# The last two chunks of a fused four-layer kernel: key norms, mixing weights and statistics change engine

## What was changed

All of it acts in `finish()`, but for two semaphores of the attention stage that become one. The rest:

- The Newton steps of the key norms leave DVE. DVE sums the squares and makes the first guess (`guess_of`), POOL runs two and a half Newton rounds in 13 dependent instructions (`key_root`), and DVE takes the reciprocal and scales the keys (`scaled_keys`). Three pieces (row 0, row 1, rows 2 and 3) replace two (row 0, rows 1 to 3). The keys and values of a row are waited for apart from its queries.
- POOL makes four scaled copies of the mixing weights (wk and wr times mu and nu) once. Pairs 0 to 2 multiply both neighbours by them on PE, twice the products, and have no nu part on ACT and no mu part on DVE. Pair 3 is mixed as before.
- The statistics of chunk 6's last norm are taken by DVE (`moments_of`) instead of ACT and POOL. The result of pairs 2 and 3 lies in another tile.
- One of the two last products of state and query goes from DVE to POOL, the norm of pair 3 from ACT to DVE, and the order on ACT is another.

```diff
...
-                    def scan_row(b):
-                        lo = (4, 6, 4, 6)[b]
+                    def key_value_row(b):
+                        pe.wait_ge(fin_turned, b + 1)
                         if b >= 2:
-                            pe.wait_ge(fin_kvq, 2 * b - 2)
-                        pe.wait_ge(fin_turned, BATCH if b else 1)
-                        for n, (a, z) in enumerate(((0, 512), (512, 768))):
-                            product(bank[lo + n][:, 0:z - a],
-                                    [(wide_b[:, k, b * P:b * P + P], wkvq[:, k, a:z]) for k in range(KD)]
-                                    ).then_inc(fin_kv_ps, 1)
+                            pe.wait_ge(fin_kvq, 2 * (b - 2) + 1)
+                        product(bank[KEY_BANK[b]][:],
+                                [(wide_b[:, k, b * P:b * P + P], wkvq[:, k, 0:512]) for k in range(KD)]
+                                ).then_inc(fin_kv_ps, 1)
+                    def query_row(b):
+                        if b:
+                            pe.wait_ge(fin_kvq, 2 * b)
+                        product(bank[5][:, 0:DIM],
+                                [(wide_b[:, k, b * P:b * P + P], wkvq[:, k, 512:768]) for k in range(KD)]
+                                ).then_inc(fin_kv_ps, 1)
...
                     def pair_products(g, n):
+                        rows = slice(2 * n, 2 * n + 2)
+                        keys, gates = pair_banks(g)[1:]
+                        mixw = t["mixw"]
+                        pe.wait_ge(pair_x3T_in, 2 * g + 2)
+                        if g:
+                            pe.wait_ge(pair_sig, g)
+                        else:
+                            pe.wait_ge(mixw_done, 4 * KD)
+                        for m in range(KD):
+                            ins = product(keys[:, m * DIM:m * DIM + DIM].rearrange("p (b n) -> p b n", b=2),
+                                          [(mixw[:, k, w, m * P:m * P + P], x3T[:, k, rows, 1 - w:P + 1 - w])
+                                           for w in range(2) for k in range(KD)])
+                        ins.then_inc(pair_dk, 1)
+                        if g:
+                            pe.wait_ge(pair_gated, g)
+                        for r in range(2):
+                            ins = product(gates[:, r * DIM:r * DIM + DIM],
+                                          [(x3T[:, k, 2 * n + r, 1 - w:P + 1 - w], mixw[:, k, 2 + w, :])
+                                           for w in range(2) for k in range(KD)])
+                        ins.then_inc(pair_dr, 1)
...
+                    key_value_row(0)
+                    query_row(0)
                     for b in range(1, BATCH):
                         turn_row(b)
                     for b in range(1, BATCH):
-                        scan_row(b)
+                        key_value_row(b)
+                        query_row(b)
...
                 def start():
...
+                    def last_parts(g, n):
+                        rows = slice(2 * n, 2 * n + 2)
+                        act.wait_ge(pair_x3T_in, 2 * g + 2)
+                        act.wait_ge(pair_dv, g - 1)
                         for dst, nu in ((wide_a, nu_k), (wide_b, nu_r)):
                             for k in range(KD):
                                 nc.scalar.activation(dst[:, k, n * DIM:n * DIM + DIM].rearrange("p (b n) -> p b n", b=2),
                                                      x3T[:, k, rows, 0:P], ACT.Copy,
-                                                     scale=nu[:, k:k + 1]).then_inc(pair_part, 1)
+                                                     scale=nu[:, k:k + 1]).then_inc(last_part, 1)
...
                     def mix_gates(g, n):
                         if g == 2:
-                            act.wait_ge(out_done, 16 * (LAST - 1 + 2))
+                            act.wait_ge(fin_sq, 2 * BATCH - 2)
                         act.wait_ge(pair_dr, g + 1)
-                        nc.scalar.activation(y4[:, 2 * n:2 * n + 2, :], pair_banks(g)[2][:].rearrange("p (b d) -> p b d", b=2),
+                        nc.scalar.activation(pair_result(t, g)[:, 2 * n:2 * n + 2, :], pair_banks(g)[2][:].rearrange("p (b d) -> p b d", b=2),
                                              ACT.Tanh, scale=0.5).then_inc(pair_sig, 1)
...
                     x2_rows(0, range(1))
...
+                    key_value_row(0)
                     x2_rows(1, range(1, BATCH))
                     for b in range(1, BATCH):
                         turned_row(b)
-                    kvq_row(1)
-                    state_tanh(0, 0)
-                    state_tanh(0, 1)
-                    kvq_row(2)
-                    kvq_row(3)
+                    query_row(0)
+                    key_value_row(1)
                     act.wait_ge(sq_done, (d + 1) * 2 * BATCH)
                     sqf = Sq[:].rearrange("p b d -> p (b d)")
                     nc.scalar.activation(tmpf[:, 0:half_cols], sqf, ACT.Tanh, scale=0.5).then_inc(sq_tanh, 1)
                     nc.scalar.activation(tmpf[:, half_cols:], sqf, ACT.Square).then_inc(sq_tanh, 1)
+                    query_row(1)
+                    state_tanh(0, 0)
+                    key_value_row(2)
+                    state_tanh(0, 1)
+                    query_row(2)
+                    key_value_row(3)
+                    query_row(3)
                     add_rows(0, x3, range(BATCH), ln3_steps, d * N_LN3 + 2)
                     add_squares(0, x3, range(BATCH))
                     state_tanh(1, 0)
...
                     state_tanh(3, 1)
                     act.wait_ge(fin_rs, 2)
                     scaled_rows(x3, range(0, 2), t["rstd3"], t["shift3"], pair_norm3)
-                    add_rows(2, y4, range(BATCH), pair_y4, 2)
                     gate_parts(slice(2, 3), 6)
                     turned_pair(2, 0)
-                    add_squares(2, y4, range(BATCH))
                     gate_parts(slice(3, 4), 8)
-                    act.wait_ge(fin_rs, 3)
-                    scaled_rows(y4, range(0, 2), t["rstd4"], t["shift4"], pair_out)
-                    scaled_rows(y4, range(2, 4), t["rstd4"], t["shift4"], pair_out)
                     key_acts(2, 0)
-                    act.wait_ge(rs4, LAST - 1 + 1)
-                    act.wait_ge(fin_sq, 2 * BATCH)
-                    scaled_rows(x3, range(2, 4), t["rstd3"], t["shift3"], pair_norm3, out=x1in)
                     mix_gates(2, 0)
                     turned_pair(3, 1)
+                    last_parts(3, 1)
                     key_acts(3, 1)
+                    act.wait_ge(rs4, LAST)
+                    scaled_rows(y4, range(0, 2), t["rstd2"], t["shift2"], pair_out)
                     mix_gates(3, 1)
-                    act.wait_ge(rs4, LAST - 1 + 2)
-                    scaled_rows(y4, range(0, 2), t["rstd4"], t["shift4"], pair_out)
+                    scaled_rows(y4, range(2, 4), t["rstd2"], t["shift2"], pair_out)
+                    act.wait_ge(rs4, LAST + 1)
+                    scaled_rows(t["x1res"], range(0, 2), t["rstd4"], t["shift4"], pair_out)
...
+                    def mix_weights():
+                        pool.wait_ge(prep, 6)
+                        pool.wait_ge(w12_ps, CHUNKS * KH)
+                        for k in range(KD):
+                            for w, (src, by) in enumerate(((wk, mu_k), (wk, nu_k), (wr, mu_r), (wr, nu_r))):
+                                nc.gpsimd.tensor_scalar(t["mixw"][:, k, w, :], src[:, k, :], by[:, k:k + 1], None,
+                                                        ALU.mult).then_inc(mixw_done, 1)
+                    def key_root(n, rows):
+                        x, y, z = (t[a][:, rows].rearrange("p b n -> p (b n)") for a in ("norm", "root", "newton"))
+                        steps = Steps(pool, norm_root, NORM_STEPS)
+                        steps.begin(n)
+                        pool.wait_ge(norm_guess, n + 1)
+                        for last in (False, False, True):
+                            w = x if last else y
+                            if last:
+                                steps.wait()
+                                steps.done(nc.gpsimd.tensor_tensor(x, x, y, ALU.mult))
+                            steps.wait()
+                            steps.done(nc.gpsimd.tensor_tensor(z, w, y, ALU.mult))
+                            if not last:
+                                steps.wait()
+                                steps.done(nc.gpsimd.tensor_tensor(z, z, x, ALU.mult))
+                            steps.wait()
+                            steps.done(nc.gpsimd.tensor_scalar(z, z, -0.5, 1.5, ALU.mult, ALU.add))
+                            steps.wait()
+                            steps.done(nc.gpsimd.tensor_tensor(w, w, z, ALU.mult))
+                        steps.wait()
+                        steps.done(nc.gpsimd.tensor_scalar(x, x, 1.0, 1e-6, ALU.mult, ALU.add))
+                        steps.end()
...
```

(129 more changed lines are left out.)

87 lines of the change are left out of this document (45 added, 42 removed).

## The computation

```python
def _L1_attn_ref(x, W_k, W_v, W_q):          # scan over the 4 batch rows, 32 blocks of 8x8 state
    def step(S, kvq):
        k_t, v_t, q_t = kvq
        k_norm = k_t / (jnp.linalg.norm(k_t, axis=-1, keepdims=True) + 1e-06)
        retrieved = jnp.einsum('bnij,bnj->bni', S, k_norm)
        delta = v_t - retrieved
        S_new = jnp.tanh(S + jnp.einsum('bni,bnj->bnij', delta, k_norm))
        Sq = jnp.einsum('bnij,bnj->bni', S_new, q_t).reshape(B_, n)
        return (S_new, Sq * jax.nn.silu(Sq))
    return jax.lax.scan(step, S0, (k, v, q))[1]

def _L1_ffn_ref(x, W_r, W_k, W_v, mu_r, mu_k):
    x_prev = jnp.concatenate([jnp.zeros((B, 1, C), x.dtype), x[:, :-1, :]], axis=1)
    xr = mu_r * x + (1.0 - mu_r) * x_prev
    xk = mu_k * x + (1.0 - mu_k) * x_prev
    r = jax.nn.sigmoid(jnp.einsum('btc,dc->btd', xr, W_r))
    k_act = jnp.square(jax.nn.relu(jnp.einsum('btc,dc->btd', xk, W_k)))
    return r * jnp.einsum('btc,dc->btd', k_act, W_v)

x = _layernorm(x + _L0_attn_ref(...)); x = _layernorm(x + _L0_ffn_ref(...))
x = _layernorm(x + _L1_attn_ref(x, W_k, W_v, W_q)); x = _layernorm(x + _L1_ffn_ref(...))
```

## Where the time went without the edit

| | before |
|---|---|
| time, median of 3 runs | 1162.82 us (1160.6 to 1163.19) |
| profiled execution, its own time | 1163.83 us |
| span of the profile | 1161.9 us, 16453 instructions |
| PE, PEld busy | 1082.7 us (93%), 837.5 us (72%) |
| DVE, ACT, POOL busy | 961.9 us (83%), 607.4 us (52%), 484.9 us (42%) |
| chain that ended last | DVE 58%, PE 22%, issue 9%, POOL 5%, ACT 4% |
| DVE, last four of 40 slices, tenths busy | 8 9 9 5 |
| PE, the same | 7 1 5 5 |
| granted clock of PE, the same, tenths | 8 6 7 7 |
| ACT and POOL, the same | 3 4 5 5 and 3 3 3 1 |

### One profiled run, no edit

The page is one execution under the profiler, slowest core; times in us unless marked ns, Lnnn a source line. Parts: engine busy times, 40 slices in busy tenths (PEclk is TensorE's granted clock), DMA queues, the critical chain, the costliest instruction groups (busy, mean ns, idle before and its releaser), DMA issues.

```text
span 1161.9 us, 16453 instructions
## 1 busy us (share of the span) xinstructions
PE 1082.7 (93%) x5761; PEld 837.5 (72%) x5761; DVE 961.9 (83%) x1401; ACT 607.4 (52%) x1039; POOL 484.9 (42%) x379
## 2 busy tenths in 40 slices
PE   6999999999999999999999999999999999997155
PEld 2566666677787777788778787877888787785043
DVE  3688888972034998999899899989988998999995
ACT  1345555554436346645745564475457456553455
POOL 1277777775333244433324433442443244331331
PEclk9999999999999999999999999999999999998677
DMA  6436655623531430423234043313413331430001
GB/s 210 151 116 226 222 205 208 252 94 109 164 108 55 143 111 21 143 73 127 61 113 153 18 126 90 122 52 102 132 62 108 90 109 41 123 91 1 0 1 39
DMA packets 45051, 127.02 MB, mean 109 GB/s; under 512 B 4288, under 2 KB 21440, under 8 KB 43072
## 3 DMA queue, kind: packets, MB, share of 16 engines
q1 hardware_dynamic: 44128, 114.72, 31.0%
q10 hardware_dynamic: 864, 11.54, 2.6%
HBM read 117.86 MB, written 19.92 MB: 119 GB/s over the span
## 4 chain that ended last, share of the span: by engine, by line
DVE 58%; PE 22%; issue 9%; POOL 5%; ACT 4%; DMA 1%; DVEq 0%; POOLq 0%; ACTq 0%; SPq 0%
DVE tmp L2051 7%; PE lower L1172 6%; DVE tmp L2041 6%; PE lower L446 5%; DVE Sq L2043 5%; DVE tmp L2057 5%; DVE delta L2053 4%; PE bank L1172 4%; DVE stats L146 2%; PE lower L546 2%; DVE delta L2055 2%; DVE S L2059 2%; POOL state L720 2%; POOL rgn L729 2%; DVE newton L218 1%
## 5 line engine op out<-in xcount | busy, mean ns | idle before, releaser
L1866 POOL TENSOR_TENSOR a_lo<-whole,a_hi 128x512 fp32r<-128x512 f32 x128 | 181.9, 1439 | 268.4 <-ACT a_hi L1489 197.1
L1172 PE MATMUL lower<-b_hi,ring 128*128 128x512 f32 x512 | 193.5, 396 | 1.4 <-ACT a_hi L1489 1.4
L1172 PE MATMUL lower<-b_lo,ring 128*128 128x512 f32 x512 | 190.6, 390 | 1.7 <-POOL b_lo L1866 1.7
L1172 PE MATMUL lower<-a_hi,ring 128*128 128x512 f32 x496 | 186.3, 394 | 1.7 <-issue 1.7
L1172 PE MATMUL lower<-a_lo,ring 128*128 128x512 f32 x496 | 184.1, 389 | 0.2 <-POOL a_lo L1866 0.2
L1866 POOL TENSOR_TENSOR b_lo<-whole,b_hi 128x512 fp32r<-128x512 f32 x64 | 93.6, 1470 | 145.5 <-ACT b_hi L1489 145.5
L1472 ACT ACTIVATE S<-S 128x1024 f32<-128x1024 f32 x56 | 58.6, 1058 | 182.9 <-DVE S L2059 182.9
L1488 ACT ACTIVATE whole<-lower,hs 128x512 f32<-128x512 f32 x126 | 86.3, 685 | 76.7 <-PE lower L1172 74.8
L446 PE MATMUL lower<-wa,xT 128*128 128x512 f32 x240 | 112.3, 612 | 10.9 <-DMA wa<-wa_dram 8.0
L1172 PEld LDWEIGHTS lower<-b_hi,ring 128*128 128x128 f32 x512 | 96.1, 188 | 21.9 <-issue 1.8
L1172 PEld LDWEIGHTS lower<-b_lo,ring 128*128 128x128 f32 x512 | 96.0, 188 | 22.0 <-POOL b_lo L1866 2.3
(11 more groups left out here) (275 smaller groups left out, 2353.4 us busy)
## 6 DMA issues: line engine op xcount, KB each, us to landing
ring<-ffn_copy_dram SPq DMA_DIRECT2D x128, 512.0 KB, 3.6
look<-ffn_dram ACTq DMA_DIRECT2D x6, 1879.0 KB, 6.9
ffn_copy_dram<-ffn_dram SPq DMA_DIRECT2D x4, 2112.0 KB, 11.0
xT<-xT_dram SPq DMA_DIRECT2D x8, 512.0 KB, 7.9
rope<-rope_dram SPq DMA_DIRECT2D x8, 512.0 KB, 7.7
xtok<-x_dram SPq DMA_DIRECT2D x8, 512.0 KB, 3.8
x1in<-x_dram SPq DMA_DIRECT2D x8, 512.0 KB, 4.7
x1res<-x_dram SPq DMA_DIRECT2D x8, 512.0 KB, 3.3
```

The lines of the kernel that those rows point to most:

```text
L1172: ins = nc.tensor.matmul(out, a, b, start=(first and n == 0), stop=(last and n == len(pairs) - 1))
L1866: nc.gpsimd.tensor_tensor(lo[:, m, :], t["whole"][:, m % 4, :], hi[:, m, :].bitcast(F32), ALU.subtract).then_inc(lo_done, 1)
```

## On the chip

About level: a run takes 0.33% less time than it did.

| | before | after |
|---|---|---|
| time, median of 6 runs each | 1163.01 us (1160.6 to 1163.6) | 1158.57 us (1157.65 to 1160.04) |
| ratio, 95% interval | | 0.9967 (0.9955 to 0.9978) |
| profiled execution, its own time and span | 1163.83, 1161.9 us | 1158.47, 1156.6 us |
| DVE, ACT, POOL busy | 961.9, 607.4, 484.9 us | 956.8, 597.8, 514.4 us |
| PE busy | 1082.7 us | 1091.3 us |

The kernel is 4.4 us faster by the medians (2.6 to 5.2 us by the interval); 10 us were forecast. To compare the traces, times are counted from the first residual row of chunk 7 on DVE (1057.07 us before, 1055.95 after; the 1.1 us between those two lie outside the changed stage). Half steps are counted from those of batch row 1, as the state of row 0 needs no product with an earlier state.

The account below looks back on a forecast made before the run. DVE, almost gapless in the last 104 us until pair 3, was taken as the bound: 9.5 us off DVE, less 2.5 us on PE, plus 3 us at the end, is 10 us, giving 1152.8 us (range 1149.0 to 1157.5).

Parts of the forecast that it names:

- Newton rounds: Key norms: rounds leaving DVE free 3.2 us (rows 1 to 3) and about 2.5 us (row 0); extra pieces and guesses return 1.4.
- a piece of 13 steps: Newton steps on POOL: about 0.3 us each, 4 us a piece, with other DVE work of 4 us or more beside it.
- one wait of 1.74 us: DVE's wait for the last key row, ahead of the guesses: claimed to stay.
- Mixing: Pairs 0 to 2: 1.6 us a pair, 4.8 us in all, leaves DVE; PE gets twice the products, 2.5 us taken off.
- hold up pair 3 by 2 to 3 us: PE: pair 2 needs 10 us instead of 7 and may delay the transposes of pair 3 by that much.
- The wait of 6.09 us ahead of pair 3: Pair 3's wait: about 3 us should go, with its norm on DVE and ACT scaling chunk 6's outputs behind it.
- the last product: One product of state and query leaves DVE, counted as 1.2 us.
- the earlier scan: DVE's scan begins before all of the norms are done, counted as some 1 to 2 us.
- The rival of the prediction: POOL steps 0.6 us, pieces waited for 3 to 4, pair 3 5 us later, ACT stalls: 1166 us; slower by over 0.2%: 0.04.

## Afterwards

### Why the prediction was wrong

The forecast was 10 us faster, by VectorE (DVE) time removed; the kernel became 4.4 us faster. The direction was right, the size was not.

**The main cause.** The gain of 4.4 us is that of the Newton rounds on GpSimd (POOL). With the rounds back on VectorE the kernel took 1161.65 us, 0.5 us under the kernel before; with the mixing of pairs 0 to 2 back as it was it took 1157.59 us, 4.6 us under it; with both back, 1161.74 us, 0.35 us under it. So of the three parts the Newton move is worth about 4 us (3.3 us by the length of the changed stage in the traces), the mixing on TensorE (PE) as built nothing that shows, and the new order with its statistics 0.35 us, within what the measurement can tell.

**Newton rounds: 3.2 + 2.5 - 1.4 = 4.3 us forecast.** Measured 4.2 us with the mixing left as before, 3.9 us as built, and 2.3 us with the scaled weights made by ScalarE (ACT). The size was about right, but by luck and not for the reason given. The forecast put a piece of 13 steps at 4 us, hidden beside other VectorE work, and left one wait of 1.74 us standing; the three pieces took 5.1, 7.9 and 7.0 us, and the waits came to 5.3 us. A step was as fast as forecast only where VectorE did not read two SBUF tensors: a Newton step of 32 columns took 0.25 us, and 1.10 us beside the first state product or the gating of chunk 6. The second piece took 7.9 us (1073.53 to 1081.45), and VectorE waited 1.26 us for it. In the run with the rounds on VectorE they took 7.7 us in three pieces, more than the 5.6 us of the two pieces before, and 5.2 us of those came back, as waits (5.3 us after the change, 1.73 us in that run) and in one multiply (2.30 us against 0.69 us).

**Mixing: 4.8 us off VectorE less 2.5 us on TensorE.** Here a step failed: the sum had no term for the eight scaled weight copies on GpSimd. They took 10.2 us in front of the roots of x2 (the normed rows that the keys are made from), which began 2.7 us late; TensorE then stood idle for 3.6 us and did the first key product in part at the low clock (granted clock 0.66; 4.41 us for the eight instructions instead of 2.85), and the first key squares came 4.3 us late. With the copies on ScalarE, where they took 3.3 us of idle time, the kernel took 1157.00 us, and the mixing on TensorE is then worth 0.6 us, not told from nothing (1.9 us by the stage in the traces), and 2.5 us with the Newton rounds on VectorE, which is the 2.3 us forecast. That TensorE would hold up pair 3 by 2 to 3 us came out at 3.0 us: its work on pair 2 took 9.0 us, not the 10 us forecast, and it began late, as shown below.

**The wait of 6.09 us ahead of pair 3, of which 3 us were to go, the last product (1.2 us) and the earlier scan (1 to 2 us).** This is the largest miss. Together they were counted at 5 to 6 us and brought 0.35 us. The wait was read from its releaser, ScalarE, and from the queue ahead of it. But in the trace of before TensorE was busy with pair 2 up to 1144.3 us without a gap, and the norm of pair 3 was complete at 1144.27; the two ended together (ACT, then PE):

```profile
1143.20 1.07 ACT L1650 ACTIVATE x1in<-x,shift,rstd 128x256 f32<-128x256 f32 x2
```

```profile
1141.11 3.20 PE L1172 MATMUL bank<-wr,wide_b 128*128 128x256 f32 x8
1144.33 0.66 PE L1374 MATMUL bank<-ident,x1in 128*128 128x128 f32 x4
```

In the run that undid both the Newton move and the mixing, and so kept the norm on VectorE, the rows were ready 1.4 us sooner and TensorE 0.5 us. The earlier scan was paid for by the third Newton piece: in that run VectorE began batch row 1 of the scan 28.8 us after chunk 7's first residual row, against 29.1 us before, and batch row 2 at 42.9 us, against 41.9.

The product of state and query that went from VectorE to GpSimd was counted as 1.2 us won. GpSimd took 3.18 us for it, and had it ahead of the mean that the norm of pair 2 waits for. Before the change that mean stood right behind ScalarE's sums:

```profile
1125.44 0.23 POOL L1917 TENSOR_SCALAR mean<-mv 128x2 f32<-128x2 f32 x1 [8.49 <-ACT x L1696]
```

From pair 2's residual rows to its norm it took 6.7 us before (1123.06 to 1129.73) and 8.9 us after (1118.99 to 1127.87), while TensorE stood idle for 4.86 us ahead of pair 2's transposes; the chain that ended last runs through this product. Putting the mean first should give back up to 2.2 us, an estimate from these rows that no run tested.

**The sum itself.** The terms named for VectorE add up to 10.3 us, and the text said about 8. With its own terms the forecast would have been 12.3 us: 4.3 for the Newton rounds, 2.3 for the mixing and 5.7 for the rest. Measured, in the same order: 3.9 to 4.2, about 0, and 0.35 us.

**The rival of the prediction** (steps of 0.6 us beside a busy VectorE, TensorE at the low clock, 1166 us) named real effects. Both appear, but in places: the 13 steps of the second piece took 0.6 us each from start to start, seven of the 39 Newton steps took over 1 us, and the low clock cost the first key product 1.6 us.

**Collisions between GpSimd and VectorE.** That they shut each other out is shown: the same multiply of 512 columns took 2.30 us while GpSimd multiplied state by queries, 0.69 us where GpSimd had finished, and 0.69 us when it was put one half step earlier, ahead of that work. That order, with the scaled weights made by ScalarE, gave 1155.13 us, against 1157.00 us without it. The slow multiply did not wait for GpSimd's last Newton step, which ended at 1088.92 us, 4.5 us before the multiply began. The Trainium skill (SBUF — State Buffer, Who interferes with whom) says that a VectorE instruction with two SBUF inputs contends with a GpSimd one that reads SBUF, and that the second to start waits for the first to end. The trace agrees: 0.25 us against 1.10 us on one side, 0.69 us against 2.30 us on the other, and beside VectorE's reductions and its products with a PSUM operand the steps of 64 columns kept to 0.24 to 0.32 us (1083.8 to 1087.5 us).

**Left open.** Whether the last 3.0 us at pair 3 could be had by mixing pair 2 alone as before was not tried, nor was the mean of pair 2 put ahead of the last product on GpSimd. The run with weights on ScalarE and Newton rounds on VectorE was 2.3 us slower than with the weights alone moved, less than the 4 us of the other two comparisons; by the length of the stage in the traces the three comparisons lie closer (2.5 us against 3.3 and 3.4), and why they differ was not isolated.

### What to carry to other kernels

When work moves to another engine, list what stands ahead of its next critical instruction there: ten microseconds of weight scaling on an idle-looking GpSimd took away what the doubled products saved (0.5 us under the kernel before instead of 2.8 us, with the Newton rounds on VectorE). Before a wait is booked as gain, look at when every engine behind it is free, not only at the one that released it; here TensorE came free in the same 0.1 us as the late norm. Here small dependent steps went well to GpSimd beside VectorE instructions that read PSUM or one tensor, and badly beside those that read two tensors from SBUF.

### What the runs showed of the hardware

The low clock of TensorE moved with the gap ahead of it. After the change TensorE was idle for 3.60 us before the turning of row 0, and the product of row 0 took 4.41 us (granted clock 0.66 from 1063 to 1068 us). With the weights on ScalarE that gap was 0.76 us and the product took 2.85 us, but the idle time of 2.12 us between rows 0 and 1, at one place, was followed by 6.24 us for the next twelve instructions instead of 4.54 us (granted clock 0.69 from 1068 to 1073 us). The first product became 1.6 us shorter and the ones behind it 1.7 us longer. The Trainium skill (TensorE: Matmul & The Clock Gate, What's actually happening) tells of two levels, 1.2 and 2.4 GHz, set by how busy TensorE has just been; the traces agree: in the kernel before, eight products of a pair took 3.78 us at a granted clock of 0.50 and 1.89 to 1.99 us at 1.00.
